# A hybrid convolution and attention block on eight cores: one list of single-operation steps for each engine, and PSUM divided anew

**Profiler page.** How to read it: one execution, slowest core, us unless ns; L and a number is a source line. 1 busy time by engine, 2 the same in 40 slices (tenths; PEclk the granted TensorE clock), 3 DMA queues, 4 the chain that set the end, 5 groups by cost and what they waited for, 6 DMA issues and landing times.

```text
span 281.1 us, 5062 instructions; the slowest of 8 cores (272.9 to 281.1 us)
## 1 busy us (share of the span) xinstructions
PE 247.2 (88%) x1949; PEld 161.9 (58%) x1949; DVE 187.7 (67%) x426; ACT 110.1 (39%) x209; POOL 68.9 (25%) x101
## 2 busy tenths in 40 slices
PE   2997998899997984989995999989999989899972
PEld 0435776655565661656773775576777736566641
DVE  3586659972469896588887689974545451378762
ACT  1029323234253614443123231462544402078881
POOL 8732000220013111112211111001333341135542
PEclk9998599959799996899998699999999999999998
DMA  7830000000000748699500099039500000000112
GB/s 183 209 65 2 1 0 0 2 0 0 3 0 0 187 64 166 251 170 189 104 2 0 0 170 139 0 70 173 71 3 2 2 0 2 0 1 27 49 35 63
DMA packets 28132, 16.91 MB, mean 60 GB/s; under 512 B 25646, under 2 KB 26889, under 8 KB 28061
## 3 DMA queue, kind: packets, MB, share of 16 engines
q1 hardware_dynamic: 28110, 16.61, 29.7%
HBM read 13.93 MB, written 6.01 MB: 71 GB/s over the span
## 4 chain that ended last, share of the span: by engine, by line
PE 48%; issue 23%; DVE 14%; POOL 6%; ACT 5%; DMA 2%; POOLq 0%; DVEq 0%; ACTq 0%
PE bank L733 11%; PE bank L628 5%; PE bank L818 5%; PE bank L807 4%; POOL qkl L586 4%; PE bank L874 3%; PE bank L695 2%; PE bank L879 2%; PE bank L785 2%; PE bank L677 2%; PE bank L886 2%; PE bank L712 2%; DMA x<-in_x 2%; PE bank L843 1%; PE bank L824 1%
## 5 line engine op out<-in xcount | busy, mean ns | idle before, releaser
L733 PE MATMUL bank<-qkh,wch 128*98 128x419 f16 x156 | 57.4, 368 | 1.7 <-POOL qkl L586 1.7
L733 PE MATMUL bank<-qkl,wch 128*98 128x419 f16 x156 | 56.8, 364 | 0.0
L733 PE MATMUL bank<-qkh,wcl 128*98 128x419 f16 x156 | 56.6, 363 | 0.0
L586 POOL TENSOR_TENSOR qkl<-pl,qkh 128x465 f16<-128x465 f32 x18 | 20.7, 1150 | 119.0 <-ACT qkh L921 119.0
L733 PEld LDWEIGHTS bank<-qkh,wch 128*98 128x98 f16 x156 | 20.8, 133 | 15.2 <-issue 4.2
L733 PEld LDWEIGHTS bank<-qkh,wcl 128*98 128x98 f16 x156 | 20.7, 133 | 10.0
L733 PEld LDWEIGHTS bank<-qkl,wch 128*98 128x98 f16 x156 | 20.8, 134 | 8.2 <-issue 0.2
L628 PE MATMUL bank<-x 96*128 96x512 bf16 x57 | 19.6, 488 | 5.4 <-DMA x<-in_x 5.4
L1027 ACT ACTIVATE ex<-ex,sc 98x392 f32<-98x392 f32 x12 | 7.5, 622 | 39.2 <-DVE ex L1317 39.2
L874 PE MATMUL bank<-w1t 96*128 96x384 bf16 x92 | 20.7, 326 | 0.0
L921 ACT ACTIVATE qkh<-pl 128x465 f16<-128x465 f32 x21 | 12.2, 583 | 19.0 <-DVE pl L1203 19.0
(11 more groups left out here) (207 smaller groups left out, 466.5 us busy)
## 6 DMA issues: line engine op xcount, KB each, us to landing
ring<-v_strips SPq DMA_DIRECT2D x14, 504.0 KB
v_strips<-v_image SPq DMA_DIRECT2D x1, 3255.0 KB
v_image<-ring SPq DMA_DIRECT2D x1, 1176.0 KB
out<-xo SPq DMA_DIRECT2D x7, 168.0 KB, 2.0
ah<-in_L_conv_w_dm SPq DMA_DIRECT2D x1, 600.2 KB
pl<-in_L_conv_w_dm SPq DMA_DIRECT2D x1, 600.2 KB, 9.2
x<-in_x SPq DMA_DIRECT2D x1, 504.0 KB, 4.6
x<-in_x SPq DMA_DIRECT2D x1, 336.0 KB, 5.4
```

What stands on the lines that cost most here:

```text
L586: e.tensor_tensor(qkl[:, k, :], pl[:, k, :], qkh[:, k, :], ALU.subtract).then_inc(qk_lo, 1)
L733: last = e.matmul(conv_bank(gg), wt[:, weight(k, part), y * 2 * NO:(y + 1) * 2 * NO], rhs, start=(part == 0 and y == 0 and term == 0), sto ...
```

**Timings so far.**

| what | value |
|---|---|
| time, median of 3 runs | 282.12 us (281.53 to 282.5) |
| the profiled execution, slowest core | 281.1 us |
| spans of the eight cores | 272.9 to 281.1 us |
| TensorE busy | 247.2 us, 88% |
| VectorE busy | 187.7 us, 67% |
| ScalarE busy | 110.1 us, 39% |
| GpSimd busy | 68.9 us, 25% |
| mean granted TensorE clock, this core | 0.935 |

**Computes.**

```python
qkv = einsum('oc,bchw->bohw', w_qkv, gn(x)) + b_qkv
attn = softmax(conv7x7(concat(q * scale, k), w_dm) + b_dm + bias_table)
x = x + w_proj @ sum_over_49(v_window * attn) + b_proj
t = tokens(x)
y = (q1 @ k1.T * D ** -0.5) @ v1        # q1, k1, v1 of ln(t); no softmax
t = t + y @ Wff + bff
t = t + qlinear(relu(qlinear(ln(t), W1, b1)), W2, b2)
```

**Patch.**

- ORDER is gone. Each engine has a list of its own (PE_STEPS, ACT_STEPS, DVE_STEPS, POOL_STEPS), and nearly every step is one operation with its own semaphore count, computed from the lists. What was one stage, such as the eviction of a product or the softmax of a unit, is now several steps that stand apart, with other work between them.
- A part of a product is three steps of four matmuls, one for each of the three terms, so a product of two parts is six runs of four. The number of matmuls is the same. Each run waits only for what it reads.
- PSUM: the turned logits have banks 3 and 6 to themselves, the turned probabilities banks 4 and 7 (2 for the last two units), and the later raw q and k share bank 2 with the turned weights of the layers behind. Before, logits and the second half of the probabilities shared banks 3 and 6, and the other half used bank 4.
- The normalised image is written in four pieces, two on VectorE and two on ScalarE, instead of two on VectorE. The scaling of the q and k weights moves from VectorE to ScalarE. The taps are combined straight from the loaded weights; a copy of three of them is made by GpSimd, instead of a copy of all seven by ScalarE and VectorE.
- The throw-away matmuls at the start read a tile of ones that VectorE fills, and so don't wait for the image; there are 18 + 4 of them before the group statistics in place of 14.

```diff
+PE_STEPS = """
+spin 18 begin; spin 4 raw; wqk 0; wqk 1; mean; var; sums; spin 7 raw; raw 0 1; raw 0 0; wsum; qsum;
+raw 0 3; raw 0 2; w 0 1; w 0 0; raw 1 0; vt; val 0; val 1; val 2; w 1 0; c 0 0 1 lh; c 0 0 0 hh;
+c 0 0 1 hh; c 0 0 0 hl; w 1 1; c 0 0 0 lh; c 0 0 1 hl; c 0 1 1 hh; val 3; w 2 1; c 0 1 0 hl; w 2 0;
+c 0 1 0 hh; val 5; c 0 1 1 hl; val 4; c 0 1 1 lh; c 0 1 0 lh; c 0 2 1 hh; c 0 2 0 hh; raw 1 1; w 3 1;
+w 3 0; c 0 2 1 lh; c 0 2 0 hl; c 0 2 1 hl; c 0 2 0 lh; prep 0; w 4 0; c 0 3 1 hh; c 0 3 0 lh; raw 1 2;
+w 4 1; c 0 3 1 lh; c 0 3 0 hh; c 0 3 1 hl; c 0 3 0 hl; c 0 4 1 hl; raw 1 3; w 5 0; c 0 4 0 hl; w 5 1;
+prep 1; val 6; c 0 4 1 hh; w 6 0; c 0 4 1 lh; c 0 4 0 lh; c 0 4 0 hh; c 0 5 1 lh; c 0 5 1 hl; c 0 5 0 hl;
+c 0 5 1 hh; c 0 5 0 lh; c 0 5 0 hh; c 0 6 0 hl; c 0 6 0 hh; c 0 6 0 lh; c 1 0 0 hh; c 1 0 0 hl; c 1 0 0 lh;
+c 1 0 1 lh; c 1 0 1 hl; c 1 0 1 hh; c 1 1 1 lh; lt 0; prep 2; lt 1; c 1 1 0 hl; c 1 1 1 hh; c 1 1 1 hl;
...
+lt 3; pt 0 1; c 1 2 0 hl; c 1 3 0 lh; pt 0 0; raw 2 1; c 1 3 1 hh; c 1 3 1 hl; c 1 3 1 lh; prep 4; raw 2 2;
+c 1 3 0 hl; pt 1 0; c 1 3 0 hh; c 1 4 0 lh; pt 1 1; raw 2 3; c 1 4 0 hh; c 1 4 1 lh; c 1 4 1 hh;
...
+c 2 2 1 hl; c 2 3 0 hh; pt 4 0; c 2 3 0 hl; c 2 3 1 lh; pt 4 1; c 2 3 1 hl; c 2 3 0 lh; c 2 3 1 hh;
+c 2 4 1 lh; c 2 4 1 hl; c 2 4 1 hh; c 2 4 0 hh; pt 5 0; pt 5 1; c 2 4 0 lh; c 2 4 0 hl; c 2 5 1 lh; pt 6 0;
+c 2 5 0 lh; c 2 5 1 hh; pt 6 1; c 2 5 0 hh; c 2 5 0 hl; c 2 5 1 hl; c 2 6 0 lh; pt 7 0; c 2 6 0 hh;
+c 2 6 0 hl; spin 8 seam; lt 8; pt 7 1; lt 9; spin 8 seam; spin 6 seam; pt 8 0; pt 8 1; lt 10; lt 11;
+pt 9 1; pt 9 0; spin 5 seam; vs 1; vs 0; spin 2 value; spin 2 value; pt 10 0; vs 2; vs 3; pt 10 1; vs 4;
+proj 0; vs 5; vs 6; pt 11 1; vs 7; spin 2 value; pt 11 0; proj 1; vs 9; vs 8; tt 0; vs 11; tt 1; vs 10;
...
+DVE_STEPS = """
+fill; ones; bs 0; bs 1; bs 2; bs 3; ag0; gn 0; gn 1; gn 2; sc 0; gn 3; sc 1; sc 2; gn 4; xn 1; xn 0;
+comb 1 mA; xf 0 G 0; zs 0; zs 1; comb 1 cA; vpow; vback; zs 2; zs 3; bias 1; xf 0 P 0; xf 0 G 1; xf 0 Z 0;
+comb 2 mA; xf 0 P 1; xf 0 Z 1; low 0 0; xf 0 G 2; xf 0 P 2; xf 0 G 3; xf 0 Z 2; xf 0 P 3; low 0 1;
+xf 0 Z 3; comb 1 mB; comb 1 cB; comb 3 cA; ql 0 0; comb 2 mB; comb 2 cB; xf 0 D 0; comb 2 cA; low 1 0;
...
-        raw_ps, gn_ps = (PS[2], PS[0], PS[1]), PS[5]
+        raw_ps, gn_ps = (PS[2], PS[0], PS[1], PS[2]), PS[5]
+        sum_ps, var_ps = PS[4], PS[3]
         wt_ps = (PS[3], PS[4])
-        prep_ps = PS[7]
-        value_ps = (PS[6], PS[7], PS[2])
+        prep_ps = PS[2]
+        value_ps = (PS[6], PS[7])
+        lt_ps = (PS[3], PS[6])
         z_ps = (PS[7], PS[0])
         proj_ps, tok1_ps, gram_ps = PS[5], (PS[2], PS[3]), PS[1]
-        tok_t_ps, spin_ps = PS[4], PS[2]
+        tok_t_ps, spin_ps = PS[4], {"begin": PS[2], "raw": PS[2], "free": PS[7], "seam": PS[0], "value": PS[1]}
         token_ps, attn_ps, warm_ps = (PS[3], PS[0]), (PS[6], PS[6]), PS[7]
...
-            return lt_bank(g) if vy else PS[2] if g % 2 and g >= UNITS - 4 else PS[4]
+            return (PS[2] if g >= UNITS - 2 else PS[7]) if vy else PS[4]
...
-            def spin(count, bank):
-
+            def spin(count, where):
...
+                if where == "begin":
+                    e.wait_ge(fill_ok, 1)
+                elif where == "seam":
+                    conv_released(e, *PRODUCTS[-3])
+                elif where == "value":
+                    conv_released(e, *PRODUCTS[-2])
+                if where in ("seam", "value"):
+                    e.wait_ge(xb_ok, 1)
+                    left, right = x1_high[:, 0:128], x1_high[:, 0:512]
+                else:
+                    left, right = h16[:, 0, 0:128], ones16
                 for n in range(count):
...
-            def conv(h, k, part):
-
-                gg = product(h, k)
-                if part == 0:
-                    if h == 0:
-                        e.wait_ge(wcl_ok, weight(k, GROUPS[k] - 1) + 1)
-                    e.wait_ge(qk_lo, gg + 1)
-                    if gg >= 3:
-                        conv_released(e, gg - 3)
+            def conv(h, k, part, term):
+                step = ("c", h, k, part, term)
+                if FIRST_TERM[h, k] == step:
+                    n = PRODUCTS.index((h, k))
+                    if n >= 3:
+                        conv_released(e, *PRODUCTS[n - 3])
+                e.wait_ge(qk_hi, A["qh", h, k])
+                if h == 0:
+                    e.wait_ge(wch_ok, A["wch", k, part])
+                if term == "hl":
+                    low_ready(e, h, k)
+                if term == "lh" and h == 0:
+                    e.wait_ge(wcl_ok, V["low", k, part])
+                wt, src = wcl if term == "lh" else wch, qkl if term == "hl" else qkh
                 for y in range(YT):
-                    for term, (wt, src) in enumerate(((wch, qkh), (wch, qkl), (wcl, qkh))):
-                        rhs = src[:, k, y * TILES + part:(y + ROWS2) * TILES + part - 1]
-                        last = e.matmul(conv_bank(gg), wt[:, weight(k, part), y * 2 * NO:(y + 1) * 2 * NO], rhs,
-                                        start=(part == 0 and y == 0 and term == 0),
-                                        stop=(part == GROUPS[k] - 1 and y == YT - 1 and term == 2))
-                if part == GROUPS[k] - 1:
+                    rhs = src[:, k, y * TILES + part:(y + ROWS2) * TILES + part - 1]
+                    last = e.matmul(conv_out(h, k), wt[:, weight(k, part), y * 2 * NO:(y + 1) * 2 * NO], rhs,
+                                    start=(FIRST_TERM[h, k] == step and y == 0),
+                                    stop=(LAST_TERM[h, k] == step and y == YT - 1))
+                if LAST_TERM[h, k] == step:
                     last.then_inc(conv_ok, 1)
...
-            def soft_max(g):
-
-                e.wait_ge(lg_ok, LAST_LG * (g // 4 + 1))
...
-                e.wait_ge(ev_free, len(KDVE) * (g // 4 + 1))
+            def logits_turn(g):
+                h = g // 4
+                e.wait_ge(ev_ok, max(V["ev", h, op] for op in ("l0", "l1", "l2", "l3")))
                 if g >= 2:
-                    e.wait_ge(al_ok, 2 * g - 2)
+                    e.wait_ge(sub_ok, V["sub", g - 2])
+                elif g == 1:
+                    e.wait_ge(v_out, A["vout", 6])
+                else:
+                    e.wait_ge(wcl_ok, V["low", INF, 0])
                 for x in range(T):
...
-            def probs(g):
-
-                e.wait_ge(exw_ok, g + 1)
-                if 0 < g < UNITS - 3:
-                    e.wait_ge(al_ok, 2 * g - 1)
-                elif g == UNITS - 3:
-                    e.wait_ge(raw_ok, 4 * NH)
-                elif g:
-                    e.wait_ge(al_ok, 2 * g - 3)
-                for vy in range(2):
-                    o0 = LEAD - QW * (2 * (g % 2) + vy)
-                    for px in range(T):
-                        o = px * SEG + o0
-                        last = e.transpose(probs_bank(g, vy)[0:NQ, px:T * (HB - 1) + px + 1:T],
-                                           exw[:, g % 2 * 2 + vy, o:o + NQ], ident[0:HB, 0:HB])
-                    last.then_inc(pt_ok, 1)
+            def probs_turn(g, vy):
+                e.wait_ge(exw_ok, V["exw", g, vy])
+                if vy == 0:
+                    if g:
+                        e.wait_ge(al_ok, V["al", g - 1, 0])
+                    else:
+                        e.wait_ge(wcl_ok, V["low", MONE, 1])
+                elif g == 0:
+                    e.wait_ge(v_out, A["vout", 5])
+                elif g == UNITS - 2:
+                    e.wait_ge(raw_ok, A["raw", NH - 1, 3])
+                    e.wait_ge(prep_ok, NPREP)
+                else:
+                    e.wait_ge(al_ok, V["al", g - 1, 1])
+                o0 = LEAD - QW * (2 * (g % 2) + vy)
...
+            def normalised(n):
+                e.wait_ge(gn_neg, 1)
+                r0, r1 = XN_ROWS[n]
+                e.activation(xp_v[0:C, PAD + r0:PAD + r1, PAD:PAD + W], x1_rows[:, r0:r1, :], ACT.Identity,
+                             bias=gdv[:, 2:3], scale=gdv[:, 3:4]).then_inc(xna_ok, 1)
+
```

More of the change, by code:

```diff
@@ L105 @@
[L105 to L176, removed]
@@ L179 @@
-ORDER = order()
+NPREP = 2 + 2 * FF
+XN_ROWS = ((0, 13), (13, 32), (32, 45), (45, 56))
+PE_STEPS = """
[3 more added lines that the diff above has]
+c 0 1 0 hh; val 5; c 0 1 1 hl; val 4; c 0 1 1 lh; c 0 1 0 lh; c 0 2 1 hh; c 0 2 0 hh; raw 1 1; w 3 1;
@@ new lines @@
+t1 2; q8 1; t1 3; h8 0 0; relu 0 1; h8 0 1; ss 2; ss 3; relu 0 2; h8 0 2; q8 2; t1 4; h8 1 0; relu 1 1;
+q8 3; h8 1 1; t1 5; relu 1 2; h8 1 2; ss 4; h8 2 0; t1 6; relu 2 2; quant 7; yb 0; h8 2 2; q8 4; ss 5;
+relu 2 1; h8 2 1; relu 3 1; h8 3 1; yb 1; h8 3 0; ss 6; relu 3 2; h8 3 2; q8 5; yb 2; h8 4 0; q8 6;
+relu 4 2; relu 4 1; h8 4 1; yb 3; h8 4 2; h8 5 0; relu 5 1; h8 5 1; yb 4; relu 5 2; h8 5 2; h8 6 0;
+relu 6 1; h8 6 1; relu 6 2; yb 5; h8 6 2; yb 6;
+"""
+POOL_STEPS = """
+const ident; const taps; const last; const slots; const gmat; const edges; const ones; const gk;
```

(173 more changed lines are left out.)

1308 lines of the change are left out of this document (714 added, 594 removed).

**Effect.** The edit saved 9.7% of the run time.

The kernel after takes 254.78 us (median of 4 runs, 254.22 to 255.6), the kernel before, on the same chip, 282.27 us. The ratio is 0.9032, with a 95% interval from 0.9007 to 0.9058. I had predicted 271 us and a range from 261 us. The direction was right, the size far too small. Some executions of a program on all eight cores show a lower clock on one die and take longer, so times and ratios here leave those out, and of the kernel with the new banks alone, whose profile was taken in such an execution, lengths and idle times are read on core 5, of the other die.

The account below looks back on a forecast made before the run. The prediction took TensorE to bound the kernel from the start of the convolution, so only idle and low-clock time could be won: 282 - 6 (logits' waits) - 3 (clock) - 2 (first weights) - 1 (finer steps) + 1 (semaphores) = 271 us, range 261 to 280.

Parts of the forecast that it names:

- the two waits for the low half of the probabilities: Convolution and seam: turned logits waited 8.2 us for the shared bank; 6 us of this counted as won.
- 2 us for the first weights: Transposes of the first weights waited 2.9 us for combined taps; splitting steps and skipping copies wins 2 us.
- 3 us of clock: In the two stretches with the logits' waits the clock lost 1.1 and 3.4 us; 3 us counted as won.
- logits with banks of their own: Convolution and seam: logits would wait only for the subtraction two units back, winning 6 of 8.2 us.
- the 1.1 us that I read from a window ending at 110 us: Clock loss read in one 10 us stretch with a logits' wait, at a granted clock of 0.89.
- no net gain there: Front: the earlier throw-away matmuls end before the statistics are ready, so the 4.1 us lost to the clock stay.
- the first 12 us of the convolution: Window read as running at 0.66 of the clock, 4.1 us lost, with no net gain expected.
- nothing from the end: TensorE busy for only 5.10 of the last 11.10 us; a chain of evictions that no order shortens.
- perhaps 1 us before it: Before the last tiles at the end, finer steps win perhaps 1 us.
- 1 us lost to more waits: Cost set against the gains: more waits on more semaphores, 1 us.

**Why the prediction was wrong.**

**The step that failed: what the convolution stage can win.** I counted only the two waits for the low half of the probabilities (8.2 us, of which 6), 2 us for the first weights and 3 us of clock: 11 us. The stage won 24.6 us. The trace of before had the larger number: over the whole convolution TensorE was busy for 123.1 of 137.7 us at a mean clock of 0.90, so there were 14.7 us idle and up to a tenth of the stage lost to the clock. The change took the idle time down to 0.5 us and the clock up to 0.98. Against my 11 us that is 6.2 us more idle time (14.2 for 8), 5.8 us more clock (8.8 for 3), and 1.6 us of work that moved to the front. I had named a few waits and kept the rest as given; when a whole schedule is redone, the bound is the stage's idle time and what it lost to the clock (14.7 us and about 13.8 us, an estimate from the mean clock of 0.90), not the longest wait.

**The cause that I gave doesn't bring the gain.** I put most of it down to logits with banks of their own. With the new banks alone in the old kernel the time was 286.2 us, 1.0% more than before: the two waits for the low half went, but the raw products and the turned weights, which now share a bank, waited for each other, and TensorE was still idle for 13.8 us in the convolution.

**The main cause is the order of single steps, above all in the convolution.** With the old order put back from the first product to the end of the seam, and all else new (banks, waits, front, later stages), the kernel took 279.9 us, a ratio of 0.9876 to before where the full change has 0.9032; its convolution had 14.2 us of idle time again. Neither the banks alone nor everything except the order gives the gain. But 7.9 of these 14.2 us were waits for the one bank that raw products and turned weights share in the new division, so the 8.4% that the old order costs here is its price together with the new banks. Whether the new order would gain as much with the old banks was not run.

Two parts of the order were also put back one by one. With only VectorE's evictions and transforms grouped again, and TensorE's list untouched, it took 270.9 us (ratio 0.9586) with 10.4 us idle in the convolution. With only the parts of a product whole again in TensorE's list, it took 265.9 us (ratio 0.9372) with 7.9 us idle. The two prices, 5.5% and 3.4% of the time before, together come near the 8.4% of the full old order, which holds both; that they simply add up was not run.

The mechanism is that of a queue that can't be overtaken. VectorE works its list in order, and in the kernel before 4.0 us of transforms for later products and 3.9 us of the next unit's softmax stood ahead of the low half (1.03 us) that TensorE was waiting for; the same pattern came back when VectorE's steps were grouped again (a wait of 2.70 us behind 3.9 us of transforms). VectorE isn't overloaded: it has 97.8 us of work in 113.1 us. The Trainium skill, "Trainium Architecture — The Big Picture", section "What this means for kernel authors", says that the engines are independent and that one holds up another only where a semaphore stands between them; the trace agrees, and adds that such a wait costs whatever stands ahead of the awaited step in the other's list. The Trainium skill, "TensorE: Matmul & The Clock Gate", section "Architectural detail: the array is 16× 32×32, not 1× 128×128", says that ScalarE and VectorE take their queues strictly in order; the trace agrees, with VectorE's rows in list order while TensorE stood still for 4.90 us.

**The clock was sized too low.** I counted 3 us. The same products and transposes took about 8.8 us less TensorE time in the convolution (10.4 us less 1.6 us of moved steps). The low stretches of the kernel before follow its gaps: behind that of 4.90 us, which ended at 109.3 us, it was 0.50 up to 114 us, and 1.00 from 115 us on. So that wait cost about 3.4 us of clock (an estimate from windows of 3 us) and not the 1.1 us that I read from a window ending at 110 us, and the other wait for the low half cost as much. Behind the 2.02 us wait for the taps, where I had counted no clock at all, it was 0.50 from 57 to 63 us, another 3 us lost. From 42 us to the end of the convolution the kernel after has 1.00 throughout. Every experiment that brought idle time back brought a lower clock too: 0.98 at 0.5 us idle, 0.95 at 7.9, 0.94 at 10.4 and at 14.2 us. The Trainium skill, "TensorE: Matmul & The Clock Gate", section "HAM oscillation — how this bites in real kernels", describes this pair, a wait that lets the clock fall so that the next work starts slowly; the trace agrees with the numbers just given. So a gap can have two prices, and the second comes after it. Not every gap pays it, and not every core: behind a gap of 1.49 us, which ended at 87.1 us, the clock stayed at 1.00, and the 2.02 us gap for the taps was followed by a low stretch on four cores (0.50 from 57 to 60 us) and by none on three others.

**The front: right in direction, too kind.** I expected no net gain there, because the throw-away matmuls end before the statistics are ready. They do, at 9.1 us, and the front became 2.7 us longer on the slowest core (1.5 us on average), with a mean clock of 0.69 instead of 0.89; some of the longer time is two steps more. I had also misread where the low clock stood: of the window from 28 to 40 us, which I called the first 12 us of the convolution, 5.2 us belong to the front. The convolution started at 33.2 us and ran low for 2.9 us; in the kernel after it ran low for 5.3 us. Twelve more throw-away matmuls moved the fall of the clock from about 14 to about 19 us, brought the first product no sooner on average over the cores (34.6 for 33.9 us), and left the time unchanged (ratio 0.9032 again).

**The seam and the end: as expected, and one gain missed.** I expected nothing from the end and perhaps 1 us before it, and 1 us lost to more waits. The seam, VectorE's softmax of the last head, is 11.3 us long in both, and the feed-forward 42.0 us in both, although its list was redone as well. The price for more waits doesn't show: TensorE is idle for 0.5 us in the whole convolution. The weighted sum and the rest of the Gram matrix, which I hadn't counted, gave 5.6 us together (56.9 to 51.3 us); part of that is work moved, as the transposes of the last tile now stand in the feed-forward and there are fewer fillers ahead of it, and part is idle time, 2.8 us before and 0.5 us after.

**What to carry to other kernels.**

- For a change that redoes the order, bound the gain by stage: its length less TensorE's busy time, plus what the clock lost there. Single waits show where it comes from, not how much there is.
- Where one engine waits for another, look at what stands ahead of the awaited operation in the other's list. If it is work for later, split the stage and let the awaited step go first; grouping VectorE's steps again, in its list alone, cost 5.5%.
- Cut long runs of matmuls where that lets another engine drain a bank in between, and choose buffers and order together: here the same division of PSUM cost 1.0% under the old order, and 7.9 us of waits for its shared bank when the old order was put back into the new kernel.
- Compare a stage on all cores before a difference of 1 or 2 us is read from the slowest one, as that can be another core each time.

**What the hardware showed.**

The clock came back late in the front, though TensorE was busy. In the kernel after the granted clock was 0.50 from 14 us on, through 5.27 us of back-to-back fp32 value products (29.6 to 34.9 us), and rose only at about 41.2 us (the window from 40 to 42 us has a mean of 0.71), 5.3 us into the fp16 products of the convolution. With the longer filling it fell at about 19.0 us and rose at about 39.5 us, again 5.3 us after the first fp16 product at 34.2 us. In the kernel before it rose about 2.9 us after the first product, which there followed 1.3 us of throw-away bf16 matmuls. What TensorE has to do for the clock to rise, these runs don't settle; they show that on these three cores a clock lost in the front stayed lost through all fp32 work up to the convolution.

Equal gaps did not cost every core the same. In the kernel before all eight cores have nearly the same idle time in the convolution (13.0 to 14.7 us), but four of them ran it at a mean clock of 0.90 and took about 6 us longer than the four at 0.94 or 0.95. The slowest core sets the time, so the full price was paid.
